# Loads held back and split at the start of a four-layer cross-attention kernel, and two of four blocks of key products moved

## The diff under test

Six things change. (1) The query weights are loaded as two halves with a semaphore each, and the query product waits for its half only. (2) The transposed context is loaded in three pieces with a semaphore each. (3) SyncE waits between loads: for `x` before `wk0`, for the first weight half before the context, for the second before mask and identity, for `wk0` before the rest. (4) Of the key products, blocks 2 and 3 are issued behind the twelve score pieces of the first group instead of in front of them, and ScalarE evicts them behind that group's exponentials. (5) On ScalarE the split of the first context piece stands between the two query evictions. (6) Semaphores of later loads are merged (`gates` into `wv0`; `wo`, `w12`, `qkv` into `mid`), and their users wait for all of the merged loads.

```diff
--- before.py
+++ after.py
@@ -239,7 +239,7 @@
 
 
         load = {n: sem(f"load_{n}") for n in [
-            "x", "consts", "pos", "ctxT", "wq", "wk0", "gates", "mask", "ctx", "wv0", "wo", "w12", "qkv", "rot", "d1", "l1att", "kst0", "kst1", "kst2", "kst3",
+            "x", "consts", "pos", "ctxT0", "ctxT1", "ctxT2", "wq0", "wq1", "wk0", "mask", "ctx", "wv0", "mid", "rot", "d1", "l1att", "kst0", "kst1", "kst2", "kst3",
             "mem", "gu", "down"]}
         consts = sem("consts")
         mean_mm, centred, squared, var_mm = sem("mean_mm"), sem("centred"), sem("squared"), sem("var_mm")
@@ -339,12 +339,19 @@
                 sp.dma_start(dst, src).then_inc(load[s], 16)
 
             ld(x[:, :, :], ins["xT"], "x")
+            half = F0 // 2
+            ld(wq[:, :, 0:half], ins["wq"][:, :, 0:half], "wq0")
             ld(vec[:, :], ins["vec"], "consts")
-            ld(wq, ins["wq"], "wq")
+            ld(wq[:, :, half:F0], ins["wq"][:, :, half:F0], "wq1")
+            sp.wait_ge(load["x"], 16)
             ld(wk0, ins["wk0"], "wk0")
-            ld(rawT[:, :], ins["ctxT"], "ctxT")
+            sp.wait_ge(load["wq0"], 16)
+            for j, (k0, k1) in enumerate(PIECES):
+                ld(rawT[:, k0:k1], ins["ctxT"][:, k0:k1], f"ctxT{j}")
+            sp.wait_ge(load["wq1"], 16)
             ld(mask_u8, ins["mask"].partition_broadcast(P), "mask")
             ld(ident[:, :], ins["ident"], "mask")
+            sp.wait_ge(load["wk0"], 16)
             ld(rawn[:, 0:FULL, :], ins["ctx"][0:FULL * P, :].rearrange("(c p) d -> p c d", p=P), "ctx")
             ld(rawn[0:TAIL, FULL:CHUNKS, :], ins["ctx"][FULL * P:SK, :].rearrange("(c p) d -> p c d", p=TAIL), "ctx")
             ld(postab, ins["postab"], "pos")
@@ -352,13 +359,13 @@
             ld(tt_i, ins["tt"].partition_broadcast(P), "pos")
             ld(hmask8[:, :], ins["hmask8"], "pos")
             ld(hmask4[:, :], ins["hmask4"], "pos")
-            ld(tgate[:, :], ins["gates"].partition_broadcast(P), "gates")
+            ld(tgate[:, :], ins["gates"].partition_broadcast(P), "wv0")
             ld(wv0, ins["wv0"], "wv0")
-            ld(wo, ins["wo"], "wo")
-            ld(w1, ins["w1"], "w12")
-            ld(w2, ins["w2"], "w12")
+            ld(wo, ins["wo"], "mid")
+            ld(w1, ins["w1"], "mid")
+            ld(w2, ins["w2"], "mid")
             for e in range(2):
-                ld(wqkv[:, e, :, :], ins["qkv"][e], "qkv")
+                ld(wqkv[:, e, :, :], ins["qkv"][e], "mid")
             for e in range(2):
                 ld(wdn1[:, e, :, :], ins["dense1"][e], "d1")
             ld(wck[:, :], ins["wck"], "l1att")
@@ -481,14 +488,17 @@
             var(0)
             start_clock(EARLY[2])
             pe.wait_ge(norm_ok, 2)
-            pe.wait_ge(load["wq"], 16)
             for m in range(M0):
+                if m % 4 == 0:
+                    pe.wait_ge(load[f"wq{m // 4}"], 16)
                 last = dense(ps[:, 2 + m // 4, (m % 4) * S:(m % 4 + 1) * S],
                              [(wq[:, c, m * P:(m + 1) * P], xn[:, c, :]) for c in range(C)])
                 if m % 4 == 3:
                     last.then_inc(mm["q0"], 1)
             pe.wait_ge(load["wk0"], 16)
-            for xq in range(QP):
+
+            def q_keys(xq):
+
                 if xq % 2 == 0:
                     pe.wait_ge(ev["q0"], xq // 2 + 1)
                     pe.wait_ge(q0_odd, xq // 2 + 1)
@@ -497,6 +507,9 @@
                     last = pe.matmul(ps[:, 4 + xq, 2 * i * S:2 * (i + 1) * S], wk0[:, m, :], qbd[:, m, :, :],
                                      start=True, stop=True)
                 last.then_inc(A0["q_mm"], 1)
+
+            q_keys(0)
+            q_keys(1)
 
             a = A0
 
@@ -563,6 +576,8 @@
             for u in range(len(UNITS0[0])):
                 for j in range(NP):
                     s0_piece(0, u, j)
+            q_keys(2)
+            q_keys(3)
 
             pe.wait_ge(load["mask"], 32)
             for k in range(len(UNITS0)):
@@ -588,7 +603,7 @@
                     if k == len(UNITS0) - 1 and s < NP:
                         k_piece(s)
                     if k == len(UNITS0) - 1 and s == C0_STEP:
-                        pe.wait_ge(load["wv0"], 16)
+                        pe.wait_ge(load["wv0"], 32)
                         pe.wait_ge(a["o_ev"], k)
                         pe.wait_ge(k_fin, NP)
                         c0_heads(range(8)).then_inc(a["c_mm"], 1)
@@ -601,7 +616,7 @@
                                          start=p_ == 0, stop=p_ == M0 - 1)
                 return last
 
-            pe.wait_ge(load["wo"], 16)
+            pe.wait_ge(load["mid"], 16 * 5)
             pe.wait_ge(gfold, C + 1)
             pe.wait_ge(a["c_ev"], 2)
             o0_rows(0, 4)
@@ -616,7 +631,7 @@
                 last = pe.matmul(ps[:, 0, 0:S], wo_mean[:, p_:p_ + 1].to_broadcast([P, P]), big8[:, p_, :],
                                  start=p_ == 0, stop=p_ == M0 - 1)
             last.then_inc(mean_mm, 1)
-            pe.wait_ge(load["w12"], 32)
+            pe.wait_ge(load["mid"], 16 * 5)
             for c in range(C):
                 pe.wait_ge(norm_ok, 2 + c + 1)
                 for m in range(M0):
@@ -639,7 +654,7 @@
 
             var(2)
             pe.wait_ge(xe_l, 1)
-            pe.wait_ge(load["qkv"], 32)
+            pe.wait_ge(load["mid"], 16 * 5)
             for m in range(4):
                 if m == 2:
                     pe.wait_ge(cv_ok, 1)
@@ -1040,21 +1055,26 @@
             norm(0, None, centre=True)
             a = A0
             act.wait_ge(consts, 3)
-            for half in range(2):
+
+            def q0_even(half):
+
                 act.wait_ge(mm["q0"], half + 1)
                 act.activation(qbd[0:DH0, 4 * half:4 * half + 4, 0, :],
                                ps[0:DH0, 2 + half, 0:4 * S].rearrange("p (m t) -> p m t", m=4), ACT.Copy, scale=DH0 ** -0.5)\
                    .then_inc(ev["q0"], 1)
+
             def t0_hi(j):
                 k0, k1 = PIECES[j]
+                act.wait_ge(load[f"ctxT{j}"], 16)
                 act.activation(thi[:, k0:k1], rawT[:, k0:k1], ACT.Copy).then_inc(a["t_hi"], 1)
 
             def q0_hi(xq):
                 act.wait_ge(a["q_mm"], xq + 1)
                 act.activation(qhi[:, 4 * S * xq:4 * S * (xq + 1)], ps[:, 4 + xq, 0:4 * S], ACT.Copy).then_inc(a["q_hi"], 1)
 
-            act.wait_ge(load["ctxT"], 16)
+            q0_even(0)
             t0_hi(0)
+            q0_even(1)
             q0_hi(0)
             t0_hi(1)
             t0_hi(2)
@@ -1063,8 +1083,7 @@
             for k0, k1 in PIECES:
                 act.activation(bias[:, k0:k1], mask_u8[:, k0:k1], ACT.Identity, bias=negbig[:, 0:1], scale=BIG)\
                    .then_inc(a["bias"], 1)
-            for xq in range(1, QP):
-                q0_hi(xq)
+            q0_hi(1)
 
 
             def p0_exp(g, u):
@@ -1092,6 +1111,8 @@
 
             for u in range(len(UNITS0[0])):
                 p0_exp(0, u)
+            q0_hi(2)
+            q0_hi(3)
             for k in range(len(UNITS0)):
                 items = plan0(k)
                 for s in range(CHUNKS + 2):
@@ -1110,13 +1131,13 @@
                         rb0_out(k)
                     if k == len(UNITS0) - 2 and s < M0:
                         if s == 0:
-                            act.wait_ge(load["wo"], 16)
+                            act.wait_ge(load["mid"], 16 * 5)
                         wait(act, wo_sums, s - 2)
                         act.activation(unused[:, s % 3, :], wo[:, s, :], ACT.Copy, scale=1.0 / D, accum_out=wo_mean[:, s:s + 1])\
                            .then_inc(wo_sums, 1)
                     if k == 0 and s == CHUNKS - 1:
                         table(TANH)
-                        act.wait_ge(load["gates"], 16)
+                        act.wait_ge(load["wv0"], 32)
                         act.activation(tgate[:, :], tgate[:, :], ACT.Tanh).then_inc(gates_ok, 1)
                     if k == 1 and s == 0:
                         table(LN_EXP)
```

## The program it belongs to

```python
def _L0_xattn_ref(x, media, media_mask, ln_q_g, ln_q_b, Wq, Wkv, Wo, attn_gate, ...):
    qn = layernorm(x, ln_q_g, ln_q_b)          # x: 8 x 100 x 256
    q = qn @ Wq * scale                        # 256 -> 16 heads x 64
    kv = media @ Wkv                           # media: 8 x 1444 x 128
    k, v = jnp.split(kv, 2, axis=-1)
    q, k, v = (split_heads(q), split_heads(k), split_heads(v))
    sim = jnp.einsum('bhid,bhjd->bhij', q, k)
    sim = jnp.where(media_mask[:, None, None, :], sim, neg_inf)
    attn = jax.nn.softmax(sim, axis=-1)
    out = jnp.einsum('bhij,bhjd->bhid', attn, v)
    attn_out = out.transpose(0, 2, 1, 3).reshape(x.shape[0], x.shape[1], INNER) @ Wo
    x = x + jnp.tanh(attn_gate) * attn_out
    h = layernorm(x, ln_ff_g, ln_ff_b)
    h = jax.nn.gelu(h @ W1, approximate=False) @ W2
    return x + jnp.tanh(ff_gate) * h
...
x = _L0_xattn_ref(x, ctx_1024, mask_BxS2_bk0, ...)
x = _L1_xattn_ref(x, ctx_1024, mask_BxS_ik0, pos_1xS, ...)
x = _L2_xattn_ref(x, ctx_1024, ...)
x = _L3_xattn_ref(x, ctx_1024, ...)
```

## Where the time went without the edit

| what | value |
|---|---|
| time, median of 3 runs | 223.65 us (222.69 to 225.88) |
| profiled execution, its own time | 222.55 us |
| its span on the slowest core | 220.8 us (cores: 219.9 to 220.8) |
| granted TensorE clock, mean of the two dies | 0.996 and 0.992 |
| TensorE matmul busy | 207.9 us, 94% of the span |
| VectorE busy | 126.3 us, 57% |
| ScalarE busy | 117.4 us, 53% |
| chain that ended last | TensorE 73%, VectorE 16%, ScalarE 6% |

### One profiled run, no edit

One profiled execution on the slowest core, in us unless ns is written; L12 is line 12 of the kernel. 1 busy time (PEld: TensorE's weight loads), 2 busy tenths in 40 slices (PEclk: granted clock), 3 DMA queues, 4 the chain that ended last, 5 costly groups with the idle time before them and its releaser, 6 DMA issues.

```text
span 220.8 us, 4207 instructions; the slowest of 8 cores (219.9 to 220.8 us)
## 1 busy us (share of the span) xinstructions
PE 207.9 (94%) x1621; PEld 169.2 (77%) x1621; DVE 126.3 (57%) x329; ACT 117.4 (53%) x264; POOL 30.8 (14%) x46
## 2 busy tenths in 40 slices
PE   6999899999999999999999999899999799999891
PEld 5997788879978968899987687577777557858491
DVE  0159986668669748413027829897871503165563
ACT  2167766787649955505444921077688233054643
POOL 3006910020000420085000006600000000000000
PEclk9999999999999999999999999999999999999996
DMA  4993899940000000012443442993000000000000
GB/s 81 300 239 41 342 345 323 296 174 0 3 0 0 0 0 3 0 46 39 70 73 67 69 70 52 301 312 129 3 0 3 4 0 0 4 0 0 0 3 19
DMA packets 9238, 18.82 MB, mean 85 GB/s; under 512 B 1946, under 2 KB 6530, under 8 KB 8706
## 3 DMA queue, kind: packets, MB, share of 16 engines
q1 hardware_dynamic: 9218, 18.55, 30.5%
HBM read 16.22 MB, written 0.10 MB: 74 GB/s over the span
## 4 chain that ended last, share of the span: by engine, by line
PE 73%; DVE 16%; ACT 6%; issue 2%; DMA 1%; DVEq 0%; ACTq 0%
PE ps L539 11%; PE ps L514 7%; PE ps L523 7%; PE ps L445 6%; DVE negmin L1469 5%; PE ps L792 5%; PE ps L862 4%; PE ps L806 4%; DVE wide L1336 3%; PE ps L879 2%; PE ps L758 2%; PE ps L943 2%; PE ps L475 2%; PE ps L922 2%; PE ps L623 2%
## 5 line engine op out<-in xcount | busy, mean ns | idle before, releaser
L539 PE MATMUL ps<-pt,split 128*128 128x384 f32 (+5 forms) x144 | 35.8, 362 | 0.8 <-DVE pt L1357 0.8
L1080 ACT ACTIVATE pt<-ps 128x384 fp32r<-128x384 f32 (+5 forms) x48 | 23.6, 501 | 19.5 <-PE ps L523 19.5
L1357 DVE TENSOR_TENSOR pt<-ps,pt 128x384 fp32r<-128x384 f32 (+5 forms) x48 | 27.1, 569 | 11.7 <-ACT pt L1080 11.4
L514 PE MATMUL ps<-split,qr 128*128 128x512 f32 (+3 forms) x117 | 31.5, 398 | 0.2 <-DVE negmin L1336 0.2
L1188 ACT ACTIVATE wide<-ps 128x400 f32<-128x400 f32 (+1 forms) x48 | 20.9, 504 | 15.0 <-PE ps L792 15.0
L1336 DVE CUSTOM_DVE_ANT_0 wide<-ps,bias 128x512 f32<-128x512 f32 (+3 forms) x39 | 24.7, 654 | 5.3 <-PE ps L514 5.2
L539 PEld LDWEIGHTS ps<-pt,split 128*128 128x128 f32 (+1 forms) x144 | 23.9, 189 | 4.6 <-DVE pt L1357 2.4
L523 PE MATMUL ps<-ident,wide 128*128 128x128 f32 (+1 forms) x156 | 25.0, 273 | 0.6 <-ACT wide L1073 0.6
L1469 DVE TENSOR_REDUCE negmin<-ps 128x1 f32<-128x512 f32 (+1 forms) x39 | 23.1, 649 | 3.8 <-PE ps L758 3.2
L523 PEld LDWEIGHTS ps<-ident,wide 128*128 128x128 f32 (+1 forms) x156 | 19.3, 137 | 5.2 <-issue 1.4
L514 PEld LDWEIGHTS ps<-split,qr 128*128 128x128 f32 (+1 forms) x117 | 19.8, 185 | 3.1 <-issue 0.6
(11 more groups left out here) (234 smaller groups left out, 326.7 us busy)
## 6 DMA issues: line engine op xcount, KB each, us to landing
early<-in_gu SPq DMA_DIRECT2D x4, 688.0 KB, 8.6
early<-in_w SPq DMA_DIRECT2D x2, 1024.0 KB, 13.2
wqkv<-in_qkv SPq DMA_DIRECT2D x2, 768.0 KB, 15.8
split<-bias SPq DMA_DIRECT2D x32, 45.1 KB
early<-in_down SPq DMA_DIRECT2D x2, 640.0 KB, 11.2
early<-in_wq SPq DMA_DIRECT2D x1, 1024.0 KB, 7.7
early<-in_wo SPq DMA_DIRECT2D x1, 1024.0 KB, 10.7
wgate<-in_wgate SPq DMA_DIRECT2D x2, 512.0 KB, 11.5
```

What stands on the lines that cost most here:

```text
L514: last = pe.matmul(dst, w[:, col:col + m], v[:, k0:k1], start=i == 0, stop=i == 2)
L539: last = pe.matmul(ps[:, 6, 0:w], lh[0:kr, c, :], rh[0:kr, tt % RING, 0:w], start=c == 0 and i == 0, stop=c == CHUNKS - 1 and i == 2)
L1080: act.activation(pthi[0:kr, tt % RING, 0:w], ps[0:kr, 3 + tt % RING, 0:w], ACT.Copy).then_inc(a["pt_hi"], 1)
L1357: dve.tensor_tensor(ptlo[0:kr, tt % RING, 0:w], ps[0:kr, 3 + tt % RING, 0:w], pthi[0:kr, tt % RING, 0:w].bitcast(FP32), ALU.subtract).then ...
```

## Timing with the edit

Run time went up by 0.92%.

| | before | after |
|---|---|---|
| time, median of 20 runs each | 222.77 us (222.50 to 225.88) | 224.81 us (223.62 to 227.34) |
| ratio after to before, 95% interval | | 1.0092 (1.0078 to 1.0106) |
| profiled execution, its own time | 222.55 us | 224.03 us |
| its spans, mean of the eight cores; slowest | 220.21; 220.8 us | 221.28; 222.2 us |
| granted TensorE clock, dies | 0.996 and 0.992 | 0.992 and 0.993 |

The kernel became 0.9% slower, 2.04 us by the medians. Some executions fall into a slower state of the chip, whatever the kernel; the ratios leave them out, the medians and ranges do not. TensorE does no more work; it waits more, and nearly all of that lies in the first 32 us.

A forecast was written before the change was run, and what follows sets the result against it. It took TensorE as the bound: warming products until about 9.8 us, no gaps after 27 us. 1.45 - 0.45 - 0.59 left about 0.4 us, partly taken up, so about +0.1: 223.7 us, range 222.4 to 225.1.

The forecast's parts named there:

- the warming products and not the weights set the start: Start of the query products: TensorE's warming products run until about 9.8 us, weights are there at about 9.3; nothing starts sooner.
- 0.45 us are gained in front of the first score: First score and VectorE's reductions: earlier context piece ends a 0.47 us wait, half the key products remain; gain 0.45 us.
- 0.4 us of the key products is exposed: Before the first transpose: 1.45 us of moved key products, less 0.45 gained and 0.59 TensorE idle, leaves about 0.4 us.
- another 0.3: Score pieces before the transposes: no longer waiting for VectorE's banks, they take up some of the exposed 0.4 us.
- the loads held back have users much later: Loads delayed by SyncE's waits: all wanted much later, except mask and identity; no cost in the sum.
- the exception I named but did not price: Mask and identity: they leave after the second weight half, and the bias wants them at 15.7 us; no size given.
- The rival that I put at up to 228.5 us: First loads: mask or first pieces land 1 to 4 us late, whole chain shifts; slower by over 2%: chance 0.04.

## Looking back

### Why the prediction was wrong

I forecast 223.7 us, about 0.1 us more than before, and a range up to 225.1. The median, 224.81 us, came to lie in the range, but that is the width of the range and not the sum: the kernel is slower by 0.92% (0.78 to 1.06), 2.04 us, where I had forecast no difference.

**The main cause is the place of the two blocks of key products.** These blocks, made of the queries and the key weights, had stood in front of the first score and were put behind the first group's scores. With them moved and the loads left alone the kernel took 1.0068 times the time before (1.0046 to 1.0090). In all 16 cores of two kernels with this placement, the stretch from VectorE's first reduction of scores to the transposes was 10.55 to 10.65 us, where it had been 10.03 to 10.06, and the stretch from there to the first product with the context 3.34 to 3.36 us instead of 2.83 to 2.85. That is 0.56 + 0.51 = 1.07 us. With the products put back in front and the new loads kept, both stretches returned, to 9.96 to 10.04 and 2.83 to 2.84 us. The loads cost the smaller part: with them alone changed the kernel took 1.0031 times the time before (1.0011 to 1.0051).

**That the warming products and not the weights set the start: right for some cores only.** I had put the start of the query products at the end of TensorE's warming products. The prediction read one core, where these ended at 9.84 us; over the eight cores they ended between 7.67 and 9.84. On five of the other seven the weights were waited for, by 0.17 to 1.31 us. After the change a third thing joined them, the norm: it starts at 8.73 us on the slowest core because the vector of norm weights, issued behind the first half of the query weights, took 6.8 us to land in place of 2.4. It was waited for on five of the eight cores. I had not considered that load at all, though the diff moves it. The Trainium skill, "DMA: Bandwidth & Descriptors", says in "Queues, rings and completion order" that on each DMA engine descriptors are consumed in ring order, while completion need not follow that order. That a small load behind a large one then starts late is my inference from it; the two landing times agree with that.

**That 0.45 us are gained in front of the first score: right in size, but only with both halves of the change.** On the four cores of the changed kernel where no late load held it back (the bias waited for its load by 0.20 us at most), the first reduction of scores came 6.84 to 6.94 us behind the start of the query products, where the undisturbed value before was about 7.3. With the key products moved alone it stayed at about 7.3, since TensorE then waited 1.06 us for the queries' low part; with the loads changed alone it stayed at 7.3 too, since the key products then end no sooner.

**That 0.4 us of the key products is exposed: the step that failed.** I set 1.45 us of products against 0.45 gained and 0.59 of TensorE's idle time before the transposes, which left 0.4, and took off another 0.3 because the score pieces would no longer wait for VectorE's banks. For the transposes the size came out: 0.56 later against the first reduction, less 0.45 in front, about 0.1. The reason for the 0.3 did not. The nine score pieces before the transposes had run without a wait already, but a row's length counts the last product's run-out, which the next product overlaps. From start to start the eight key products take TensorE 1.35 us and not 1.45, and the idle slot before the transposes was 0.76 us and not 0.59; 1.35 - 0.76 is 0.59, close to the 0.56 measured. What failed is that the sum looked at TensorE alone and ended at the transposes: it had about 0.56 us for the moved blocks behind the first reduction (1.45 - 0.59 - 0.3), and they cost 1.07. VectorE was held for 1.22 us behind the key products, got the second group's three pieces late, and so delivered its low part of the first transposed chunk late: another 0.51 us at the first context product, with TensorE idle for 0.47. When the two blocks were spread behind the first and second units of scores, that second wait vanished (the stretch was 2.84 us) and the first stretch's growth went from 0.56 to 0.84 us: between the first score and the transposes TensorE and VectorE hand pieces to each other (per unit 1.94 us on VectorE, from 23.31 to 25.25 us in the kernel before, and about 2.0 on TensorE, nine pieces in 6.12 us), so there is no gap in which 1.45 us would be free.

**That the loads held back have users much later: wrong for mask and identity, the exception I named but did not price.** The bias, which turns the mask into a term for the scores, wanted them at 15.7 us; on the slowest core it started at 16.83, and the first reduction at 17.59 where it had been 16.97. The rival that I put at up to 228.5 us, a shift of the whole chain by late first loads, was real but smaller. In the means over the cores: first reduction 16.41 us in place of 16.50, so of the 0.45 us only 0.09 were left and the late loads took about 0.36. This one figure is loose: with the old loads and the key products moved, two profiled runs had the first reduction at 16.70 and 16.86 us, so runs with equal loads differ by as much. Adding 0.56 + 0.51 - 0.09 gives 0.98 us, and the mean span grew by 1.07. The profiled execution grew by 1.48, since its slowest core has the later start; the medians differ by 2.04. The last half microsecond I can't place from one profiled run of each; the runs after the change scatter more (223.62 to 227.34 us).

**What of the loads stays open.** Taking SyncE's four holds out gave 1.0068 (1.0041 to 1.0094), which can't be told from the changed kernel. With the vector in front of the weights the norm no longer waited, yet the mask's load was waited for on every core, up to 2.79 us, and the ratio was 1.0167. With mask and identity issued ahead of the context, key products in their old place, the bias waited on no core, but the context was waited for on all, up to 4.12 us: 1.0042. Each fix moved the wait to another load. Which of halving, holding and order costs how much is not settled, and ScalarE's new order, the first context split ahead of the second query eviction, was never taken out: with the mask early it held TensorE's last key blocks back by 0.31 to 2.21 us on seven cores. Nor was it tried to wait for the mask without the identity, which lies behind it on the same semaphore and which the bias does not need. The trace of the changed kernel suggests that this would have ended the bias's wait: on the slowest core the mask had landed at about 15.1 us, before the bias could start at 15.85, and only the identity came at 16.8; on the three other cores whose bias waited the mask was early too.

### What to carry to other kernels

Before work is moved from in front of a loop into it, ask whether the loop's engines hand buffers to each other without slack: there an inserted 1.45 us cost 0.8 to 1.1 us in both places tried, while the place it left had been hidden behind other engines' work. Follow an inserted block through every engine that waits for what comes behind it, up to the next point where the critical engine would idle. And when loads are reordered, list each small load that has moved behind a large one, and read all cores, since the slowest one sets the time and may wait for another load than its neighbours.

### What the runs showed of the hardware

A load of 16 KB landed 2.4 us after its issue behind 100 KB (1.8 to 2.7 over the cores), and 6.8 us after it behind a further 512 KB (3.6 to 6.8). The same kernel's cores also differ: in the kernel with only the loads changed the bias started between 14.62 and 17.57 us, over cores that run one program on equal sizes.

Eighteen equal warming products took 2.20 us on core 0 of the changed kernel and 3.80 us on core 1, with the granted clock reading 1.00 in the stretches of both. The products' starts tell more: on core 1 they lie 0.21 us apart until 9.1 us and 0.11 us apart from there, on core 0 0.11 us apart throughout. The trace's first record of the full clock stands at 9.2 us on core 1 and at 4.9 us on core 0, so the view's 1.00 ahead of that record is not a measured one, and the doubled spacing fits the lower of the two clock levels, 1.2 GHz instead of 2.4. Over the sixteen cores of the kernel before and the changed one this first record comes between 4.7 and 9.7 us, and in every one of them the halved spacing is seen within 1 us of it. It decides on which cores the warming products, and on which the transfers, are waited for; why it comes early on some cores the traces don't show.
